# k of the second layer, read by VectorE from the working bank instead of from a copy in SBUF

## The diff under test

The copy step and its tile and semaphore go. VectorE's `wkv0` waits for the k projection itself and reads the bank three times (scan, two gaps); the bank is given back after the second gap. The places of all other steps stay. The edit of the load condition in the SP program names the same loads as before: in the start iteration the list holds no `ln/1`.

```diff
-    ACTS: {..., "zT": 40.28, "k": 42.2, "v": 44.95, ...
+    ACTS: {..., "zT": 40.28, "v": 44.95, ...
...            (tail: "k@0": 20.86 and "k@1": 22.17 taken out of ACTS)
-        k_sb, v1_sb, tanh_r = sb("k_sb", [P, CH]), sb("v1_sb", [P, CH]), sb("tanh_r", [P, CH])
+        v1_sb, tanh_r = sb("v1_sb", [P, CH]), sb("tanh_r", [P, CH])
...
-                    "zhT": (h_ready, 1, 1), "k": (k_ready, 1, 1), ...
+                    "zhT": (h_ready, 1, 1), "k": (gap_done, 2, 2), ...
...
-                    elif step.startswith("ln/") and it.kind != "start":
+                    elif step.startswith("ln/") and not (it.kind == "start" and step == "ln/0"):
...
-                    elif name == "k":
-                        w = full(it, chunk, step)
-                        reuse(act, gap_done, it, chunk, 2, span)
-                        act_fn(k_sb[:, cols], w[:, cols], ACT.Copy).then_inc(k_ready, 1)
...
                     elif name == "wkv0":
-                        dve.wait_ge(k_ready, it.count(chunk, 1, 1))
+                        w = full(it, chunk, step.replace("wkv0", "k"))
...
-                            nc.vector.tensor_tensor_scan(p_pad[:, b, 1:S + 1], decay[:].broadcast_to([P, S]), k_sb[:, b * S:(b + 1) * S],
+                            nc.vector.tensor_tensor_scan(p_pad[:, b, 1:S + 1], decay[:].broadcast_to([P, S]), w[:, b * S:(b + 1) * S],
...
-                        stt(rolled(gap_y[:, cols]), rolled(k_sb[:, cols]), vec[:, V_FIRST:V_FIRST + 1], p_pad[:, seqs, 0:S], ALU.add, ALU.subtract).then_inc(gap_done, 1)
-                        stt(rolled(gap_s[:, cols]), p_pad[:, seqs, 0:S], decay[:, 0:1], rolled(k_sb[:, cols]), ALU.add, ALU.subtract).then_inc(gap_done, 1)
+                        stt(rolled(gap_y[:, cols]), rolled(w[:, cols]), vec[:, V_FIRST:V_FIRST + 1], p_pad[:, seqs, 0:S], ALU.add, ALU.subtract).then_inc(gap_done, 1)
+                        stt(rolled(gap_s[:, cols]), p_pad[:, seqs, 0:S], decay[:, 0:1], rolled(w[:, cols]), ALU.add, ALU.subtract).then_inc(gap_done, 1)
```

More of the change, by code:

```diff
@@ L88 @@
           "kk0": 59.75, "kk1": 59.99, "kk2": 60.45, "gr": 61.02, "kk3": 63.24, "kv0": 64.82, "kv1": 65.1},
-    ACTS: {"x1t": 31.97, "x1n": 35.82, "zhT": 37.49, "zT": 40.28, "k": 42.2, "v": 44.95, "wkv2": 45.7, "r": 46.98,
+    ACTS: {"x1t": 31.97, "x1n": 35.82, "zhT": 37.49, "zT": 40.28, "v": 44.95, "wkv2": 45.7, "r": 46.98,
           "x2": 50.94, "x2t": 51.76, "x2n": 53, "gT": 57.79, "kk0": 58.72, "kk1": 59.66, "kk2": 60.6, "gr": 61.85,
@@ L421, in two_layers @@
         xn1T_ready, h_ready, diff_done, mix_done = sem("xn1T_ready"), sem("h_ready"), sem("diff_done"), sem("mix_done")
-        k_ready, v1_ready, tanhr_ready = sem("k_ready"), sem("v1_ready"), sem("tanhr_ready")
+        v1_ready, tanhr_ready = sem("v1_ready"), sem("tanhr_ready")
         p_done, gap_done, args_done, exps_done, f2v_done = (sem("p_done"), sem("gap_done"), sem("args_done"),
@@ L454, in reader_done @@
                     "x1t": (x1tok_ready, 1, 1), "zT": (xn1T_ready, 1, 1),
-                    "zhT": (h_ready, 1, 1), "k": (k_ready, 1, 1), "v": (v1_ready, 1, 1), "r": (tanhr_ready, 1, 1),
+                    "zhT": (h_ready, 1, 1), "k": (gap_done, 2, 2), "v": (v1_ready, 1, 1), "r": (tanhr_ready, 1, 1),
                     "x2": (x2_ready, 1, 1), "x2t": (x2tok_ready, 1, 1), "gT": (g_ready, 1, 1),
```

## The computation

```python
k = xk @ Wk.T; v = xv @ Wv.T; sr = sigmoid(xr @ Wr.T)
def step(carry, kv):                 # over the tokens of a sequence
    a, b, p = carry
    ww = u + k_t
    q = maximum(p, ww)
    e1, e2 = exp(p - q), exp(ww - q)
    y = (e1 * a + e2 * v_t) / (e1 * b + e2)
    q2 = maximum(p + w, k_t)         # w = -exp(time_decay)
    f1, f2 = exp(p + w - q2), exp(k_t - q2)
    return (f1 * a + f2 * v_t, f1 * b + f2, q2), y
rwkv = sr * y
```

## The kernel as it stood

| | |
|---|---|
| median of 3 runs | 747.38 us |
| profiled execution, its own time / span | 748.66 / 746.9 us |
| mean granted TensorE clock | 0.968 |
| busy PE / DVE / ACT / POOL | 667.2 / 535.8 / 507.8 / 518.1 us |
| busy share PE / DVE / ACT / POOL | 89 / 72 / 68 / 69 % |

### Profiler output for the unedited kernel

How to read it: one execution, slowest core, us unless ns; L and a number is a source line. 1 busy time by engine, 2 the same in 40 slices (tenths; PEclk the granted TensorE clock), 3 DMA queues, 4 the chain that set the end, 5 groups by cost and what they waited for, 6 DMA issues and landing times. The chain is left out here.

```text
span 746.9 us, 14936 instructions
## 1 busy us (share of the span) xinstructions
PE 667.2 (89%) x4250; PEld 452.0 (61%) x4250; DVE 535.8 (72%) x1211; ACT 507.8 (68%) x1628; POOL 518.1 (69%) x556
## 2 busy tenths in 40 slices
PE   4399999889999999899999999899999999897736
PEld 3376677567655667566665667566665667454324
DVE  6255746698768897598768897598767897476581
ACT  1277776868697677867687677867687677874522
POOL 4175957677777788687777778686778778645443
PEclk9599999999999999999999999999999999999877
DMA  7211212021201202021111202021111202000000
GB/s 232 67 46 34 66 29 75 5 63 31 54 26 35 71 18 60 0 60 46 49 28 32 74 14 63 0 56 49 46 32 28 77 13 60 3 14 1 0 14 15
DMA packets 35463, 31.50 MB, mean 42 GB/s; under 512 B 6112, under 2 KB 32480, under 8 KB 35424
## 3 DMA queue, kind: packets, MB, share of 16 engines
q1 hardware_dynamic: 35424, 31.03, 15.4%
HBM read 7.94 MB, written 2.10 MB: 13 GB/s over the span
## 5 line engine op out<-in xcount | busy, mean ns | idle before, releaser
L769 ACT ACTIVATE probs<-s_bank,negmax 128x256 f32<-128x256 f32 (+1 forms) x512 | 208.1, 433 | 94.4 <-DVE negmax L933 94.4
L1150 POOL TENSOR_TENSOR probs<-probs,rden 128x512 f32<-128x512 f32 x192 | 210.8, 1107 | 81.0 <-DVE rden L989 80.9
L933 DVE TENSOR_REDUCE negmax<-s_bank 128x2 f32<-128x512 f32 (+1 forms) x192 | 122.8, 680 | 39.4 <-PE s_bank L595 39.1
L1158 POOL TENSOR_TENSOR direct<-direct,crossed 128x256 f32<-128x256 f32 x160 | 125.2, 807 | 34.4 <-DVE crossed L1007 34.3
L590 PE MATMUL s_bank<-k_rot,q_rot 64*128 64x256 f32 (+1 forms) x1024 | 111.8, 348 | 33.6 <-ACT probs L769 27.2
L785 ACT ACTIVATE probsT<-t_bank 128x512 f32<-128x512 f32 x192 | 118.6, 621 | 20.1 <-PE t_bank L607 19.7
L590 PEld LDWEIGHTS s_bank<-k_rot,q_rot 64*128 64x128 f32 x1024 | 77.4, 191 | 63.2 <-issue 39.2
L607 PE MATMUL t_bank<-ident,probs 128*128 128x128 f32 x768 | 112.5, 276 | 1.5 <-POOL probs L1150 1.5
L769 ACT ACTIVATION_READ_ACCUMULATOR probs<-s_bank,negmax 128x1 f32 x512 | 112.0, 219 | 0.0
L607 PEld LDWEIGHTS t_bank<-ident,probs 128*128 128x128 f32 x768 | 87.7, 140 | 36.4 <-issue 24.6
L625 PE MATMUL o_bank<-probsT,v_sb 128*64 128x256 f32 (+1 forms) x640 | 104.6, 439 | 2.0 <-ACT probsT L785 2.0
(11 more groups left out here) (156 smaller groups left out, 1277.3 us busy)
## 6 DMA issues: line engine op xcount, KB each, us to landing
q_rot<-direct SPq DMA_DIRECT2D x256, 64.0 KB, 2.0
k_rot<-direct SPq DMA_DIRECT2D x64, 64.0 KB, 2.0
x_tok<-in_x_rows SPq DMA_DIRECT2D x16, 128.0 KB, 2.4
x_cm<-in_x_cols SPq DMA_DIRECT2D x8, 256.0 KB, 3.1
out_cols<-fin SPq DMA_DIRECT2D x7, 256.0 KB, 2.1
o_T<-in_wq SPq DMA_DIRECT2D x1, 512.0 KB, 5.2
wo<-in_wo SPq DMA_DIRECT2D x1, 512.0 KB, 6.0
rot<-in_rot SPq DMA_DIRECT2D x1, 384.0 KB, 4.3
```

Source lines behind the costliest of these rows:

```text
L769: ins = act_fn(p[:, i, :], s[:, i, :], ACT.Exp, bias=negmax[:, u % S_BUFS, i:i + 1], accum_out=den[:, u % P_BUFS, i:i + 1])
L933: nc.vector.tensor_reduce(negmax[:, u % S_BUFS, 0:n], heads(s_bank[u % S_BUFS], n), AX_X, ALU.max, negate=True).then_inc(negmax_done, 1)
L1150: tt(p, p, rden[:, u % P_BUFS, 0:n].unsqueeze(2).broadcast_to([P, n, 512 // n]), ALU.mult).then_inc(normed_p, 1)
L1158: tt(direct[i % NR][:, odd, :], direct[i % NR][:, odd, :], crossed[i % 2][:, 1 - odd, :], ALU.add).then_inc(rope_done, 1)
```

## Measured

Change in run time: -0.77%.

The changed kernel takes 741.94 us (median of 13 runs, 740.52 to 746.76) against 749.03 us for the kernel before (13 runs, 745.95 to 750.28). The ratio is 0.9923, with a 95% interval of 0.9905 to 0.9941. That is 0.77% or some 5.8 us faster (4.4 to 7.1). The forecast was 746.5 us with a range of 743.5 to 749.0, and 0.15 for a gain of over 0.5%.

What follows compares the result with a forecast made beforehand. The prediction took TensorE, busy for 89% of the span, to bound the kernel where the change acts. It summed 747.4 - 1.2 (ScalarE's copy) + 0.3 (tail wait) to about 746.5 us, with a range of 743.5 to 749.0.

Steps and rivals of the forecast that it cites:

- VectorE's saving: VectorE's scan and gaps: one operand from the bank saves up to 1 us per chunk; counted as nothing, not holding up TensorE.
- The term for ScalarE: ScalarE's 0.60 us copy leaves each of 8 chunks, some 4.8 us; a quarter, 1.2 us, gained through shorter waits for exponentials.
- The hold of the bank: Middle chunk: bank held until the second gap ends, 246.14 us; v started at 247.59, so 1.45 us left and no wait.
- The strongest way to the other side: Later gaps or slower scan make v wait about 1 us in 7 chunks, about 753 us; slower by over 0.5%: 0.08.
- a wait of 0.3 us on the bank of k@0: Tail: kv0 reopens k@0's bank at once and waits about 0.3 us; v@1 waits longer, but its value is needed late.
- an operation with one operand in the bank, 687 ns: VectorE: 687 ns for 512 columns against 1.52 us for the second gap, suggesting up to 1 us less per chunk.

## Afterwards

### Why the prediction was wrong

**The main cause, which the prediction left out of its sum.** The kernel got 0.77% faster (749.03 to 741.94 us, ratio 0.9923, interval 0.9905 to 0.9941) because the two gap operations no longer read both operands from SBUF, and so VectorE and GpSimd no longer hold each other up while they run. The second gap fell from 1.52 to 0.74 us, and beside it GpSimd's square from 1.49 to 1.04 and its two normalisations from 2.48 to 2.04. With ScalarE's copy left out but the reads still from SBUF the kernel was as slow as before (1.0003, 0.9983 to 1.0024); with the copy kept and the bank read it kept the gain (0.9939, 0.9916 to 0.9961); with the copy and the scan's SBUF read kept, and only the gaps from the bank, it had it in full (0.9912, 0.9887 to 0.9937). It is not that the bank is quicker to read: in the last full chunk of the kernel before, with GpSimd idle beside them, both gaps took 0.75 us with both operands in SBUF.

**The step that failed: of VectorE's saving it said that "it does not hold up TensorE there, so I count nothing for it".** The prediction had seen that an operand in the bank would save VectorE up to 1 us per chunk, and put this at 0 in its sum. It was worth 0.60 us in each middle chunk (84.34 to 83.74), and 4.7 us of the two traces from the first k projection of a full chunk to the first half-chunk's in the tail. Two things were missed. The saving is shared with GpSimd: before, the second gap ended 0.55 us after the square did, and the square took 0.45 us longer than its undisturbed 1.04. And GpSimd does hold up TensorE, some 15 us behind its last rope additions of the chunk: these end 0.64 us earlier, the transfers of the rotated q behind them, the store of the output and the two loads in the same issuing queue move with them, x_tok lands earlier, and VectorE stands idle for x_tok (1.29 us before) ahead of its statistics, the maxima, ScalarE's exponentials and the scores. These scores start 0.76 us earlier after k, at 24.09 us instead of 24.85. One small DMA added to the queue ahead of the store, with all of VectorE's and GpSimd's savings left in place, took a middle chunk from 83.74 back to 84.30 us, where it was 84.34 before the change; the whole kernel was then at 0.9978 (0.9956 to 1.0000). TensorE also ran 0.21 us ahead from the transposes behind the earlier normalisations on (7.07 us after k before, 6.86 after), but with the queue held back that lead was lost again in the wait for the exponentials, and only 0.04 us of the period stayed.

**VectorE's own time was not the lever.** With the first gap computed twice more out of the bank, which keeps VectorE busy for 1.3 us more per chunk, the middle chunks were not longer but shorter still, 83.19 us, and the kernel was at 0.9918 (0.9887 to 0.9949).

**The term for ScalarE was sized too high.** The prediction took a quarter of the 0.60 us copy per chunk as gained, 1.2 us in all. With the bank read and the copy kept the middle chunks were 83.71 us against 83.74 without it, and with the copy left out and SBUF read 84.36 against 84.34, so it was worth nothing that can be measured there: ScalarE made up the delay in its idle time before the next relu.

**The hold of the bank went as forecast in the middle.** The change keeps k's bank until the second gap ends, and the prediction saw no wait in that for v, the next user. v was not delayed: in the chunk looked at the gaps ended 4.54 us after k, and v followed at 7.35 us, before the change at 7.56. The strongest way to the other side, 753 us by v waiting in each chunk, did not come about.

**In the tail the wait came, and its cost stays open.** The prediction gave kv0 a wait of 0.3 us on the bank of k@0. It waited 0.56 us and started 0.49 us later after k@0; v@1 waited 1.56 us for the second half's gap. From k@0 to the end of the program the changed kernel's trace is about 0.3 us longer than before (44.8 and 44.5 us), but the kernel with the added DMA, whose waits there were the same 0.56 and 1.56 us, took 42.7. So no run shows what the waits cost.

The Trainium skill, "SBUF — State Buffer", section "Who interferes with whom", states that a VectorE instruction with two SBUF inputs contends with a GpSimd instruction that reads SBUF, and that one with at most one SBUF input, outside the modes in which it uses both port pairs, one of them shared with GpSimd, does not. This trace agrees: 1.52 and 1.49 us with both in SBUF, 0.74 and 1.04 with one in the bank. The Trainium skill, in the same page's section "Summary: rules for kernel authors", states that of two such instructions the second one to issue is blocked until the first is done. The second gap's end, 0.55 us after that of the square, is near this but less than the 0.74 us that it takes alone, so the trace does not show that the gap stood still the whole time. The prediction set an operation with one operand in the bank, 687 ns, beside the second gap's 1.52 us; by that page the difference could have been read as a wait of VectorE on GpSimd, with one of GpSimd on VectorE to go with it.

**The size.** The two single traces differ by 4.6 us, four fifths of the 5.8 us of the ratio; the single executions spread over 4.3 us before and 6.2 us after, so the rest is not assigned to a mechanism.

### What to carry to other kernels

When an operand moves from SBUF to PSUM, look up which GpSimd operations run beside the reader, and count what each of the two engines loses to the other, not the reader's share alone. An engine that is only 69% busy can still set the pace if its result opens an in-order DMA queue with the next chunk's load at its end: follow the idle time of the engine that waits for that load backwards before counting a saving as off the path. And a copy taken from an engine that waits for TensorE a few operations later can be worth nothing, as it was here.

### What the runs showed of the hardware that was not expected

More work on VectorE made the chunks shorter: with two extra gap operations out of the bank the rope additions of GpSimd took 1.41 us instead of 2.11, because VectorE's `exps` arguments, a tensor-scalar operation with a single SBUF operand, no longer fell on them: they started at 333.84 us, behind the additions (331.88 to 333.29), and in the changed kernel at 330.36, among them (329.71 to 331.82). The arguments made from `gap_s` took 0.41 us each there (mean of 14), and 1.02 us in the changed kernel. So such an operation with one SBUF input can also stand against GpSimd; the Trainium skill, "SBUF — State Buffer", section "Who interferes with whom", lists tensor_scalar among those that can enter the modes that use both port pairs, with which this trace agrees. The scan did it too, with k in SBUF: it took 932 ns on average, 668 with k in the bank, and GpSimd's two additions beside it 2.19 and 1.43 us.
